# Attention on one core: projecting and rotating k first, q second, with the norms between the two rotations on GpSimd

## The diff under test

TensorE projects k of tile t+2 where it projected q, and q where it projected k. The PSUM banks change with the places: from tile 1 on, the projection in the first half goes to a score bank and the one in the second half to `work`. The waits that guard those banks move along. ScalarE's Square and Copy and VectorE's sums follow the new order. On POOL the order within a step was rotation of q, `o_lo`, rotation of k, norms, `o_lo`; it becomes rotation of k, `o_lo`, norms, rotation of q, `o_lo`. On VectorE the second sums of a step move ahead of `inverse(t+1, 0)`, `p_T(t, 3)` and `inverse(t+1, 1)`. Tile 0, which stands ahead of the steps, keeps its order.

```diff
--- before.py
+++ after.py
@@ -279,7 +279,7 @@
         o_banks = (work, bank[4])
         score_bank = lambda h: bank[h if h < 4 else (h - 2) % 4]
         out_work = score_bank(0)
-        q_work = lambda x: work if x == 0 else score_bank(4)
+        k_work = lambda x: work if x == 0 else score_bank(4)
         SPLIT_BY_ACT = 3
         FHTS = BLOCKS * KT_
         LAST = BLOCKS - 1
@@ -707,11 +707,9 @@
                 def k_project(x):
                     pe.wait_ge(a_hT_hi, START + G + x + 1)
                     pe.wait_ge(a_hT_lo, START + G + x + 1)
-                    if x == 1:
-                        pe.wait_ge(a_V_lo, START + G + 1)
                     if x >= 2:
-                        pe.wait_ge(a_O_sum[0], START + GROUPS * (G + x - 2) + 1)
-                    project(1, x, work, a_k_mm)
+                        pe.wait_ge(a_S_masked, START + (G + x - 2) * H + H // 2 + 1)
+                    project(1, x, k_work(x), a_k_mm)
 
                 def q_project(x):
                     if x == 0:
@@ -720,9 +718,11 @@
                     else:
                         pe.wait_ge(a_hT_hi, START + G + x + 1)
                         pe.wait_ge(a_hT_lo, START + G + x + 1)
+                    if x == 1:
+                        pe.wait_ge(a_V_lo, START + G + 1)
                     if x >= 2:
-                        pe.wait_ge(a_S_masked, START + (G + x - 2) * H + H // 2 + 1)
-                    project(0, x, q_work(x), a_q_mm)
+                        pe.wait_ge(a_O_sum[0], START + GROUPS * (G + x - 2) + 1)
+                    project(0, x, work, a_q_mm)
 
                 def v_project(x):
                     if x == 0:
@@ -730,8 +730,8 @@
                         pe.wait_ge(a_q_squared, START + G + 1)
                         pe.wait_ge(f_u_raw, START + l * BLOCKS * HM)
                     elif x == 1:
-                        pe.wait_ge(a_k_copied, START + G + 2)
-                        pe.wait_ge(a_k_squared, START + G + 2)
+                        pe.wait_ge(a_q_copied, START + G + 2)
+                        pe.wait_ge(a_q_squared, START + G + 2)
                     else:
                         pe.wait_ge(a_O_sum[0], START + GROUPS * (G + x - 1))
                     project(2, x, work, a_v_mm)
@@ -766,8 +766,8 @@
                         if i == 3 and x >= 2:
                             pe.wait_ge(a_out_set, START + G + x - 1)
                         if i == 1 and here(x + 1):
-                            pe.wait_ge(a_q_copied, START + G + x + 2)
-                            pe.wait_ge(a_q_squared, START + G + x + 2)
+                            pe.wait_ge(a_k_copied, START + G + x + 2)
+                            pe.wait_ge(a_k_squared, START + G + x + 2)
                         for step, (q_part, k_part) in enumerate(((0, 0), (0, 1), (1, 0))):
                             for odd in range(2):
                                 r = slice(odd * HD, odd * HD + HD)
@@ -799,8 +799,8 @@
                         if here(x + 1):
                             pe.wait_ge(a_V_lo, START + G + x + 2)
                     elif here(x + 2):
-                        pe.wait_ge(a_k_copied, START + G + x + 3)
-                        pe.wait_ge(a_k_squared, START + G + x + 3)
+                        pe.wait_ge(a_q_copied, START + G + x + 3)
+                        pe.wait_ge(a_q_squared, START + G + x + 3)
                     pe.wait_ge(a_PT_hi, START + (G + x) * PAIRS + 2 * g + 2)
                     pe.wait_ge(a_PT_lo, START + (G + x) * PAIRS + 2 * g + 2)
                     for odd in range(2):
@@ -839,7 +839,7 @@
                         if here(t + 1):
                             k_T(t + 1)
                         if here(t + 2):
-                            q_project(t + 2)
+                            k_project(t + 2)
                         if here(t + 1):
                             q_T(t + 1)
                         if here(t + 3):
@@ -852,7 +852,7 @@
                         if here(t):
                             p_T(t, 2)
                         if here(t + 2):
-                            k_project(t + 2)
+                            q_project(t + 2)
                         if here(t):
                             p_T(t, 3)
                         if here(t - 1):
@@ -1007,16 +1007,16 @@
 
                 def square(which, x):
                     act.wait_ge((a_q_mm, a_k_mm)[which], START + G + x + 1)
-                    act.wait_ge(a_ss_set, START + 2 * (G + x) + (which if x else 1 - which))
-                    act.activation(a_sq[:], (q_work(x), work)[which][:], ACT.Square).then_inc((a_q_squared, a_k_squared)[which], 1)
+                    act.wait_ge(a_ss_set, START + 2 * (G + x) + 1 - which)
+                    act.activation(a_sq[:], (work, k_work(x))[which][:], ACT.Square).then_inc((a_q_squared, a_k_squared)[which], 1)
 
                 def q_copy(x):
                     act.wait_ge(a_q_rotated, START + G + x)
-                    act.activation(a_qraw[:], q_work(x)[:], ACT.Copy).then_inc(a_q_copied, 1)
+                    act.activation(a_qraw[:], work[:], ACT.Copy).then_inc(a_q_copied, 1)
 
                 def k_copy(x):
                     act.wait_ge(a_k_rotated, START + G + x)
-                    act.activation(a_kraw[:], work[:], ACT.Copy).then_inc(a_k_copied, 1)
+                    act.activation(a_kraw[:], k_work(x)[:], ACT.Copy).then_inc(a_k_copied, 1)
 
                 def h_T(x):
                     act.wait_ge(a_hT_mm, START + G + x + 1)
@@ -1106,13 +1106,13 @@
                         if here(t + 1):
                             k_T(t + 1)
                         if here(t + 2):
-                            square(0, t + 2)
+                            square(1, t + 2)
                         if here(t + 1):
                             q_T(t + 1)
                         if here(t + 3):
                             h_T(t + 3)
                         if here(t + 2):
-                            q_copy(t + 2)
+                            k_copy(t + 2)
                         if here(t):
                             o_copy(t, 0, 0)
                             normalize(t, 3)
@@ -1122,8 +1122,8 @@
                             exp(t + 1, 0)
                             exp(t + 1, 1)
                         if here(t + 2):
-                            square(1, t + 2)
-                            k_copy(t + 2)
+                            square(0, t + 2)
+                            q_copy(t + 2)
                         if here(t):
                             p_T(t, 3)
                         if here(t + 1):
@@ -1418,7 +1418,7 @@
                         if here(t):
                             o_sum(t, 0, 0)
                         if here(t + 2):
-                            sums(0, t + 2)
+                            sums(1, t + 2)
                         if here(t + 1):
                             mask_max(t + 1, 0)
                             mask_max(t + 1, 1)
@@ -1428,13 +1428,14 @@
                         if here(t + 1):
                             mask_max(t + 1, 2)
                             mask_max(t + 1, 3)
+                        if here(t + 2):
+                            sums(0, t + 2)
+                        if here(t + 1):
                             inverse(t + 1, 0)
                         if here(t):
                             p_T(t, 3)
                         if here(t + 1):
                             inverse(t + 1, 1)
-                        if here(t + 2):
-                            sums(1, t + 2)
                     result(TILES - 1)
 
                 return Heads(head_h, head_k, head_q, body)
@@ -1618,7 +1619,7 @@
                 def rotate_q(x):
 
                     pool.wait_ge(a_q_copied, START + G + x + 1)
-                    pool.wait_ge(a_k_rotated, START + G + max(x, 1))
+                    pool.wait_ge(a_k_rotated, START + G + x + 1)
                     pool.wait_ge(a_QT_mm, START + G + x)
                     pool.tensor_tensor(halves(a_tmp[:]), halves(a_qraw[:])[:, :, ::-1, :], table(x, 1), ALU.mult)\
                         .then_inc(a_qrot_step, 1)
@@ -1629,7 +1630,7 @@
                 def rotate_k(x):
 
                     pool.wait_ge(a_k_copied, START + G + x + 1)
-                    pool.wait_ge(a_q_rotated, START + G + (x + 1 if x else 0))
+                    pool.wait_ge(a_q_rotated, START + G + x)
                     pool.wait_ge(a_KT_mm, START + G + x)
                     pool.tensor_tensor(halves(a_tmp[:]), halves(a_kraw[:])[:, :, ::-1, :], table(x, 3), ALU.mult)\
                         .then_inc(a_krot_step, 1)
@@ -1681,12 +1682,12 @@
                 clear_carry()
                 for t in STEPS:
                     if here(t + 2):
-                        rotate_q(t + 2)
+                        rotate_k(t + 2)
                     if here(t - 1):
                         o_lo(t - 1, 1)
                     if here(t + 2):
```

(2 more changed lines are left out.)

## What the kernel has to compute

```python
h = shift_token(x)
q, k, v = jnp.split(h @ wqkv, 3, axis=-1)
q, k, v = (to_heads(q), to_heads(k), to_heads(v))     # 8 heads of 64
q = l2norm(q) * qs
k = l2norm(k) * ksc
q, k = rotary_xpos(q, k)
o = local_attention(q, k, v)                          # scale 8, window 256, softmax over the own and the previous keys
x = x + o @ wo
...
def l2norm(t):
    return t / jnp.clip(jnp.linalg.norm(t, axis=-1, keepdims=True), 1e-12)
def rotary_xpos(q, k):
    ...
    q = q * cos * scale + rotate_half(q) * sin * scale
    k = k * cos / scale + rotate_half(k) * sin / scale
    return q, k
```

## Baseline

| quantity | value |
|---|---|
| time, median of 3 runs | 3240.29 us |
| time of the profiled execution | 3243.91 us |
| span of the profiled execution, first to last instruction | 3241.7 us |
| mean granted TensorE clock | 0.980 |
| TensorE busy | 3088.7 us (95%) |
| VectorE busy | 1820.4 us (56%) |
| ScalarE busy | 1490.1 us (46%) |
| GpSimd (POOL) busy | 1028.4 us (32%) |

### One profiled run, no edit

How to read it: one execution, slowest core, us unless ns; L and a number is a source line. 1 busy time by engine, 2 the same in 40 slices (tenths; PEclk the granted TensorE clock), 3 DMA queues, 4 the chain that set the end, 5 groups by cost and what they waited for, 6 DMA issues and landing times.

```text
span 3241.7 us, 48323 instructions
## 1 busy us (share of the span) xinstructions
PE 3088.7 (95%) x16534; PEld 2565.0 (79%) x16534; DVE 1820.4 (56%) x3933; ACT 1490.1 (46%) x3198; POOL 1028.4 (32%) x1670
## 2 busy tenths in 40 slices
PE   9997999999977999999998999999995999999999
PEld 8986888888866788888877888888874788887887
DVE  4655777777765333333324777777775434333332
ACT  2116888888861111111113888888883111111111
POOL 0316555665536000000044565556555100000000
PEclk8999999999988999999999999999997999999999
DMA  4421111111123111101131111111104201111110
GB/s 150 139 77 33 62 61 66 66 66 56 56 59 114 40 40 40 37 3 40 39 119 40 56 66 56 66 66 66 53 27 137 74 14 53 46 52 53 52 39 20
DMA packets 149779, 194.50 MB, mean 60 GB/s; under 512 B 23286, under 2 KB 90998, under 8 KB 149284
## 3 DMA queue, kind: packets, MB, share of 16 engines
q1 hardware_dynamic: 133700, 175.69, 16.3%
q10 hardware_dynamic: 15840, 15.73, 1.5%
HBM read 120.06 MB, written 41.95 MB: 50 GB/s over the span
## 4 chain that ended last, share of the span: by engine, by line
PE 76%; POOL 12%; issue 6%; DVE 3%; ACT 3%; POOLq 0%; DVEq 0%; SPq 0%; ACTq 0%
PE bank L343 21%; PE bank L345 21%; PE bank L344 21%; PE bank L578 4%; PE bank L812 3%; PE bank L774 3%; POOL a_tmp L1634 2%; POOL a_krot L1636 2%; PE bank L791 2%; POOL a_rt L1606 1%; POOL a_rs L1609 1%; DVE a_krot L1314 1%; POOL a_rt L1605 1%; POOL a_rt L1608 1%; ACT a_sq L1011 1%
## 5 line engine op out<-in xcount | busy, mean ns | idle before, releaser
L1171 ACT ACTIVATE f_gate<-bank,f_b 128x512 f32<-128x512 f32 (+1 forms) x176 | 121.2, 689 | 998.8 <-PE bank L345 998.8
L343 PE MATMUL bank<-f_hT_hi,f_w_hi 128*128 128x512 f32 (+1 forms) x1408 | 556.8, 395 | 15.6 <-ACT f_hT_hi L1152 14.3
L1514 DVE SCALAR_TENSOR_TENSOR f_uraw<-bank,f_b,f_gate 128x512 f32<-128x512 f32 (+1 forms) x176 | 132.0, 750 | 752.5 <-ACT f_gate L1171 752.3
L345 PE MATMUL bank<-f_hT_hi,f_w_lo 128*128 128x512 f32 (+1 forms) x1408 | 553.2, 393 | 0.0
L344 PE MATMUL bank<-f_hT_lo,f_w_hi 128*128 128x512 f32 (+1 forms) x1408 | 552.6, 392 | 0.0
L343 PEld LDWEIGHTS bank<-f_hT_hi,f_w_hi 128*128 128x128 f32 (+1 forms) x1408 | 261.1, 185 | 77.8 <-ACT f_hT_hi L1152 15.0
L1066 ACT ACTIVATE a_P<-a_S,a_bias 128x384 f32<-128x384 f32 x512 | 310.1, 611 | 6.6 <-DVE a_bias L1349 6.2
L345 PEld LDWEIGHTS bank<-f_hT_hi,f_w_lo 128*128 128x128 f32 (+1 forms) x1408 | 260.9, 185 | 64.2
L344 PEld LDWEIGHTS bank<-f_hT_lo,f_w_hi 128*128 128x128 f32 (+1 forms) x1408 | 261.1, 185 | 62.6
L1349 DVE CUSTOM_DVE_ANT_0 a_S<-bank,a_masks,a_q 128x384 f32<-128x384 f32 x512 | 295.6, 615 | 26.2 <-PE bank L774 20.7
L1059 ACT ACTIVATE a_P<-a_P,a_inv 128x384 f32<-128x384 f32 x512 | 287.2, 612 | 2.1 <-DVE a_inv L1355 0.5
(11 more groups left out here) (165 smaller groups left out, 6552.2 us busy)
## 6 DMA issues: line engine op xcount, KB each, us to landing
a_h<-x_layer_in SPq DMA_DIRECT2D x128, 128.0 KB, 2.7
a_res<-x_layer_in SPq DMA_DIRECT2D x64, 256.0 KB, 2.8
x_after_attention<-out_tiles SPq DMA_DIRECT2D x64, 256.0 KB, 2.0
f_res<-x_after_attention SPq DMA_DIRECT2D x64, 256.0 KB, 3.2
f_stage<-in_L_ffn_w SPq DMA_DIRECT2D x60, 256.0 KB, 3.4
a_V<-a_V SPq DMA_DIRECT2D x28, 512.0 KB, 5.2
f_h<-x_after_attention ACTq DMA_DIRECT2D x28, 512.0 KB, 4.2
c_x<-in_x SPq DMA_DIRECT2D x32, 256.0 KB, 2.8
```

The lines of the kernel that those rows point to most:

```text
L343: pe.matmul(dst, w[0], m[0], start=start, stop=False)
L345: return pe.matmul(dst, w[1], m[0], start=False, stop=stop)
L1514: dve.scalar_tensor_tensor(f_uraw[0:ROWS[m], m % 2, :], bank[pair_of(u, m, end)][0:ROWS[m], :], f_b1[0:ROWS[m], 0, m:m + 1], f_gate[0:ROWS ...
```

## On the chip

Change in run time: -1.5%.

The changed kernel takes 3192.84 us (median of 4 runs, 3189.57 to 3194.14), the kernel before 3240.53 us beside it (median of 4, 3239.17 to 3244.78). The ratio is 0.9849, 95% interval 0.9832 to 0.9866: 1.5% faster, 47.7 us. In the profiled executions the span falls from 3241.7 to 3191.4 us, by 50.3 us.

The account below looks back on a forecast made before the run. The prediction took attention to be bound by a tile-to-tile loop through k's rotation, norms and k_norm, making TensorE wait. Removing 62 waits of 0.64 to 0.69 us saves 40 to 43 us, giving 3199 us, range 3186 to 3222.

Parts of the forecast that it names:

- the loop alone set the pace: Attention phases: a chain through k's rotation, norms and k_norm returns every 21.48 us; k's transpose waits 0.69 us per tile.
- The timing of the new chain: Steady attention tile: norms from 722.6 to 727.6 us, some 3.3 us earlier; k_norm, behind VectorE's p_T, done at 730.4.
- The expected 0.5 us to spare for k's transpose: Steady tile: k_norm done at 730.4 us, TensorE arriving near 731.0, so the wait disappears with about 0.5 us spare.
- 2.8 us of room: Steady tile: q's rotation ends at 731.6 us, q's transpose is due near 734.4, some 2.8 us to spare.
- The feared other side: Held norms, then q's rotation, make q's transpose last, some 0.5 us more per tile: about 3270 us; slower, chance 0.06.
- the sum: Attention phases: 62 waits of 0.64 to 0.69 us removed, 40 to 43 us, less small waits coming to light.
- the weight load's longer wait: TensorE at k's transpose: weight load waits 0.88 us per tile; if that is the true wait, a few us more gain.

## Looking back

### Why the prediction was right

**The main cause.** The kernel before was held by a loop from one tile to the next: last matmul of k's projection, Square and Copy, three rotation operations on POOL (3.9 us), 14 short norm operations (5.0 us), k_norm on VectorE (0.7 us), k's transpose on TensorE, and further matmuls up to the next projection of k. In the steady state TensorE came to the transpose 0.64 us too early in every tile. The change takes the rotation out of that loop, and the wait disappears: TensorE's wait for k_norm falls from 49.7 us over 63 tiles to 7.2 us over 2, and the period, the time from tile to tile in the steady state, from 21.48 and 21.52 us (first and second layer) to 20.78 us. Predicted were 3199 us and a gain of 41 us, measured 3192.84 us and 47.7 us, ratio 0.9849 (0.9832 to 0.9866).

**That the loop alone set the pace** was argued from a wait and a chain, and is now shown. With one of the three Newton steps (four of the 14 norm operations) left out and nothing else changed, the kernel before took 3196.51 us, 0.9855 of its time, the same as the change gives within the noise. A loop 1.30 us shorter gained 0.6 to 0.7 us per tile and no more, because TensorE itself needs 20.8 us for a tile.

**That the rotation has to leave the stretch between the second projection and k_norm** is shown from two sides. With k projected first but the norms put back behind q's rotation, the kernel takes 3245.77 us where the kernel before takes 3245.69 (ratio 1.000, 0.9991 to 1.0009). With the norms between the rotations but q still projected first, so that k's rotation follows the norms, the kernel takes 3388.35 us and is 4.45% slower. The order of the projections and the place of the norms give nothing, or cost much, one by one; together they bring the 1.5%. The norms can go ahead of a rotation only if it is q's: k_norm needs the rotated k, q's own norm is applied later, to the scores. In the change and in both of these kernels the sums of the second projection also moved ahead on VectorE; whether the change would gain without that move no run shows.

**The timing of the new chain** held nearly everywhere. The norms were expected to begin 1.9 us behind the start of the Square of q, the second projection, and began 1.96 us behind it (2008.34 to 2010.30), they took 5.0 us as forecast, and k_norm was expected to start 8.96 us behind the Square, held only by VectorE's queue: 9.03 us.

**One duration was missed.** k_norm was put at 0.70 us and takes 1.10 us (median of 64; 0.69 before), because POOL is now rotating q beside it. The expected 0.5 us to spare for k's transpose are thus nearly used up: k_norm ends at 2018.47 and the transpose starts at 2018.53. For q's transpose 2.8 us of room were expected, and 2.2 us remain (2019.63 to 2021.79); q's rotation lost 0.3 us of it in the same encounter (1.63 us for its last operation, 1.30 before). Neither cost time in the steady state. The feared other side, q's transpose as the last to come, amounts to 0.3 us once.

**The term that was sized too small** is the sum, which counted 62 equal waits of 0.64 to 0.69 us, 40 to 43 us, where the two profiles differ by 50.3 us. The waits were not equal. The 0.69 us was an average over the filling of the pipeline too: in the first two periods of each layer, in which TensorE has less to do beside the loop, k's transpose waited 1.6, 0.7, 3.2 and 0 us in the kernel before, 5.5 us in all, and these periods gained 5.6 us. (One by one they gained 1.8, -0.7, 4.6 and -0.1 us: the mean granted clock there moved between 0.91 and 1.00, both ways, and in sum TensorE's busy time fell by only 0.3 us.) In the other 58 the wait was 0.64 us, which would give 37 us; measured by the start of the same VectorE operation from tile to tile they gained 42.3 us, 0.70 to 0.74 us in each steady one. That this equals the forecast sum is in part luck. The difference of some 5 us is in TensorE's busy time, which falls from 20.87 to 20.78 us in a steady period for the same 134 matmuls, at a granted clock of 1.00 in both: a wait's row was less than what the wait cost. The forecast had left room for that (a few us more, should the weight load's longer wait of 0.88 us be the true one), and the truth lies between the two rows. Another 2.4 us lie between the last tile of the first layer and the first of the second. There TensorE's busy time falls by 2.3 us for the same 3503 matmuls and the mean granted clock is 0.98 instead of 0.97, so this part looks like one of clock; why it is higher no run shows.

**Where the norms still decide** the time after the change is the first period of the second layer. With a fourth Newton step in the changed kernel (1.30 us more of norms) it grew from 17.72 to 18.97 us, at a granted clock of 1.00 in both, while the steady period stayed within 0.02 us in most tiles.

**What room is left.** With the fourth Newton step, 1.3 us more of norm work per tile and 80 us in all, the changed kernel came out some 5.8 us slower, which is not clear of the noise. TensorE is busy for 550.00 of 550 us in a steady stretch of the second layer, so making POOL or VectorE faster in attention has next to nothing left to give there.

### What to carry to other kernels

In a software pipeline, find the chain that closes on itself from one tile to the next and compare its length with the bottleneck engine's own work per tile: only the difference, here 0.7 us of 21.5, is to be had, however long the operation is that leaves the chain (here 3.9 us). When two operands need the same preparation, look which later step needs each of them first, and let the stage that both share follow the early half of the one and precede the late half of the other; check both halves of such a swap together, for either alone can be worthless or harmful. Count the filling of the pipeline apart: here four of 62 periods gave 5.6 of the 47.9 us gained between the marks. An average wait hides that.

### What the runs showed of the hardware

In these traces VectorE and POOL delay each other when VectorE's k_norm, which multiplies two SBUF tensors, meets an operation of POOL on SBUF tensors, and the one that starts later pays. k_norm is the same operation in all kernels. Where POOL had just gone idle it took 0.69 us, and POOL's subtraction behind it, which takes 0.74 us otherwise, took 1.24; this is the changed kernel with the norms put back to the end:

```profile
1904.94 0.69 DVE L1314 TENSOR_TENSOR a_krot<-a_krot,a_rs 128x512 f32<-128x512 f32 x1 [1.11 <-POOL a_q L1612]
1904.98 1.24 POOL L1616 TENSOR_TENSOR a_OT_lo<-a_O,a_OT_hi 128x256 fp32r<-128x256 f32 x1
```

Where that same subtraction came first, at 1915.67 us in the kernel before with the norms between, it took its usual time, and k_norm, started at 1915.82, took 1.12 us:

```profile
1915.67 0.72 POOL L1616 TENSOR_TENSOR a_OT_lo<-a_O,a_OT_hi 128x256 fp32r<-128x256 f32 x1
1915.82 1.12 DVE L1314 TENSOR_TENSOR a_krot<-a_krot,a_rs 128x512 f32<-128x512 f32 x1 [1.94 <-POOL a_krot L1639]
```

The Trainium skill, page "SBUF — State Buffer", section "SBUF: two separate sides", has the rule: a VectorE operation with two SBUF inputs and a GpSimd operation that reads SBUF use one shared pair of ports, whichever starts first holds it for the whole instruction, and the other waits. The trace agrees, with the 0.4 us by which k_norm grows and the 0.5 us by which the POOL operation grows when it is second.

The granted clock of TensorE fell where the wait in the loop grew. In the steady stretch of the kernel before TensorE waited 0.64 us in each period of 21.5 us, and the clock stayed at 1.00. With the norms between the rotations and k projected second, TensorE waited 1.9 us in each period of 22.8 to 24.4 us, and the clock fell in two periods of three (mean 0.93 over them), with matmuls 0.43 us apart instead of 0.23, the level of 1.2 GHz instead of 2.4, and that cost 1.59 us in each of those. Per tile that is 1.27 us for the longer wait and 1.06 us for the clock: the wait was charged almost twice, and a forecast from the wait alone came out too low. The waits alone do not tell where the clock falls. In the second period of the first layer TensorE waited 2.4 us for VectorE's `a_PT` in both kernels and 0.7 us more for k_norm in the kernel before; yet the mean granted clock there was 1.00 before and 0.92 after the change, and TensorE's busy time 18.32 and 19.72 us for the same 122 matmuls.
